# Empty gather entries spread over rows, and stores of totals with their targets loaded ahead

## The diff under test

In the table of gather entries an empty entry now holds four times its partition number (0, 4, ..., 508) in place of 0; `lane` holds minus four times the partition. SyncE reads the targets of a whole piece of totals into registers, then waits for the totals in groups of four (before: for the whole piece) and issues the stores of a group.

```diff
+STORED_EACH = 4
...
-        link(V.tensor_tensor(dst[:, :], dst[:, :], ok[:, :], ALU.mult))
-        link(V.tensor_copy(table[:, :, 1], dst[:, :]))
+        link(V.scalar_tensor_tensor(out=dst[:, :], in0=dst[:, :], scalar=lane[:, 0:1], in1=ok[:, :], op0=ALU.add, op1=ALU.mult))
+        link(V.tensor_scalar(table[:, :, 1], dst[:, :], lane[:, 0:1], None, ALU.subtract))
...
-        for o in range(WINDOWS):
-            if o % HEADS == 0:
-                sp.wait_ge(self.totalled, min(o + HEADS, WINDOWS))
-            at = sp.value_load(self.target[0:1, o:o + 1], min_val=0, max_val=BLOCKS_C - 1)
-            k, n = divmod(o, HEADS)
+        for k in range(HEAD_PIECES):
+            first, last = k * HEADS, min((k + 1) * HEADS, WINDOWS)
             h = (T + k) % 2
-            sp.dma_start(self.dram[:, ds(at, 1), :], self.totals[:, h, n:n + 1, :]).then_inc(self.heads_stored[h], 16)
+            if k == 0:
+                sp.wait_ge(self.totalled, 1)
+            targets = [sp.value_load(self.target[0:1, o:o + 1], min_val=0, max_val=BLOCKS_C - 1) for o in range(first, last)]
+            for n, at in enumerate(targets):
+                if n % STORED_EACH == 0:
+                    sp.wait_ge(self.totalled, min(first + n + STORED_EACH, last))
+                sp.dma_start(self.dram[:, ds(at, 1), :], self.totals[:, h, n:n + 1, :]).then_inc(self.heads_stored[h], 16)
```

## What the kernel has to compute

```python
def _L0_gnn_ref(x, weight, adj_val, edge_row, edge_col):
    support = jnp.matmul(x, weight)
    msgs = adj_val[:, None] * support[edge_col]
    out = jax.ops.segment_sum(msgs, edge_row, num_segments=x.shape[0])
    return out
...
x = x + _L0_gnn_ref(_layernorm(x, axis=-1), L0_gnn_weight, edge_weight, src, dst)
x = x + _L0_ffn_ref(...)
x = x + _L1_gnn_ref(_layernorm(x, axis=-1), edge_index, ...)
x = x + _L1_ffn_ref(...)
```

## Baseline

| what | value |
|---|---|
| median of three runs | 2002.96 us (2000.27 to 2004.45) |
| profiled execution: time, span | 2005.28 us, 2003.5 us |
| granted TensorE clock, mean of the span | 0.876 of full speed |
| TensorE busy | 1478.2 us (74%) |
| VectorE busy | 1094.2 us (55%) |
| GpSimd busy | 620.2 us (31%) |
| gathers of `support` (L1080), GpSimd busy | 440, 419.6 us |
| idle time of TensorE before the sums (L1155) | 110.7 us, 101.7 of it until a gather's DMA |

### Its profile

One profiled execution on the slowest core, in us unless ns is written; L12 is line 12 of the kernel. 1 busy time (PEld: TensorE's weight loads), 2 busy tenths in 40 slices (PEclk: granted clock), 3 DMA queues, 4 the chain that ended last, 5 costly groups with the idle time before them and its releaser, 6 DMA issues. The chain is left out here.

```text
span 2003.5 us, 35600 instructions
## 1 busy us (share of the span) xinstructions
PE 1478.2 (74%) x9520; PEld 1145.9 (57%) x9527; DVE 1094.2 (55%) x2238; ACT 660.3 (33%) x1716; POOL 620.2 (31%) x639
## 2 busy tenths in 40 slices
PE   0155325777777777756799999998289989969997
PEld 0033213655555545525699999997255544638996
DVE  8999988888887998955311111111730211452455
ACT  3344411555555222202244444443020100024443
POOL 0143204777777777734122222221000000000000
PEclk9955656899999998965799999999699999869999
DMA  4000002555555455551788888884625173000000
GB/s 124 0 16 23 26 1 76 169 169 172 170 170 171 127 132 136 134 69 65 278 319 318 311 321 318 310 316 170 188 92 205 65 230 115 0 24 25 14 26 26
DMA packets 103482, 281.64 MB, mean 141 GB/s; under 512 B 46054, under 2 KB 60520, under 8 KB 88313
## 3 DMA queue, kind: packets, MB, share of 16 engines
q1 hardware_dynamic: 76842, 208.19, 29.7%
q0 software_dynamic: 26560, 72.49, 13.1%
HBM read 234.37 MB, written 46.24 MB: 140 GB/s over the span
## 5 line engine op out<-in xcount | busy, mean ns | idle before, releaser
L1080 POOL DMA_INDIRECT g0a_got<-support,g0a_idx x440 | 419.6, 954 | 174.8 <-issue 129.5
L1155 PE MATMUL psum<-g0a_got,g0a_hot 128*125 128x256 f32 x880 | 256.9, 422 | 110.7 <-DMA g0a_got<-support,g0a_idx 101.7
L1155 PEld LDWEIGHTS psum<-g0a_got,g0a_hot 128*125 128x125 f32 x880 | 156.0, 197 | 194.5 <-DMA g0a_got<-support,g0a_idx 135.3
L2297 ACT ACTIVATE f0e_hidden<-psum,f_bias 128x128 f32<-128x128 f32 x448 | 160.2, 368 | 188.9 <-PE psum L2319 162.3
L2319 PE MATMUL psum<-f0e_rows_t,f0e_weights 128*128 128x128 f32 x1792 | 215.2, 278 | 9.1 <-ACT f0e_hidden L2297 8.0
L2319 PEld LDWEIGHTS psum<-f0e_rows_t,f0e_weights 128*128 128x128 f32 x1792 | 212.7, 194 | 14.4 <-issue 10.8
L1067 ACT ACTIVATE g0a_hot<-g0a_match,g0a_by 128x125 f32<-128x125 bf16 x440 | 132.2, 385 | 219.8 <-DVE g0a_match L1099 214.0
L2332 PE MATMUL psum<-f0e_weights,f0e_hidden 128*128 128x256 f32 x896 | 202.7, 379 | 0.0
L1806 PE MATMUL psum<-g1s_blocks,g_split 125*128 125x500 f16 (+1 forms) x875 | 180.3, 357 | 5.9 <-DVE g_split L1538 5.4
L2332 PEld LDWEIGHTS psum<-f0e_weights,f0e_hidden 128*128 128x128 f32 x896 | 165.9, 190 | 20.2
L2268 DVE TENSOR_SCALAR f0e_rows_t<-psum,f_gain,f_shift 128x128 f32<-128x128 f32 x112 | 40.8, 406 | 207.6 <-PE psum L2306 207.6
(11 more groups left out here) (425 smaller groups left out, 2244.9 us busy)
## 6 DMA issues: line engine op xcount, KB each, us to landing
f0e_weights<-in_f_w SPq DMA_DIRECT2D x112, 1024.0 KB, 5.0
g1s_blocks<-counts SPq DMA_DIRECT2D x45, 800.0 KB, 4.2
counts<-g1n_blocks SPq DMA_DIRECT2D x25, 800.0 KB
g0a_got<-support,g0a_idx POOLq DMA_INDIRECT x440, 3.0
counts<-g1n_totals SPq DMA_DIRECT2D x196, 32.0 KB
f0e_weights<-backs SPq DMA_DIRECT2D x5, 1120.0 KB
x_now<-in_x SPq DMA_DIRECT2D x1, 3125.0 KB
support<-g_support SPq DMA_DIRECT2D x5, 625.0 KB
```

The lines of the kernel that those rows point to most:

```text
L1080: nc.gpsimd.indirect_dma_start(out=got[:, h * H + k, :], out_offset=None, in_=values, in_offset=bass.IndirectOffsetOnAxis(ap=idx[:, h, k:k ...
L1155: mm = nc.tensor.matmul(ps[b], hot[:, k, :], got[:, k, :], start=(e == 0), stop=(e == 1))
L2297: nc.scalar.activation(hidden[:, h, :], ps_h[h % 4], ACT.Gelu, bias=bias1[:, ds(e * HC + h, 1)]).then_inc(gelu_done, 1)
```

## On the chip

Run time went down by 0.79%.

The changed kernel takes 1988.06 us (median of 6 runs, 1985.68 to 1988.89) against 2002.68 us for the kernel before beside it (1995.69 to 2004.45): 14.6 us less by these medians. The measured ratio, which is not simply their quotient, is 0.9921, 95% interval 0.9905 to 0.9937: by it the gain is 12.6 to 19.0 us. The profiled execution's span is 1986.8 us (2003.5 before, so 16.7 us less between the two traces), at a granted clock of 0.875 (0.876 before).

A forecast was written before the change was run, and what follows sets the result against it. GpSimd's gathers, one every 1.25 us, were taken to pace the aggregation, unchanged; only its end moves, to near 880 us in place of 893.5. So 13 us off 2002.96 gives 1990 us, range 1985 to 1998.

The forecast's parts named there:

- The stores end last: At the aggregation's end, SyncE's chain of stores, 1.2 us each, finishes last, at about 891.2 us against VectorE's 886.0.
- The slow gathers come from many reads of one row: Last dozen or so gathers, wholly empty, read one row 128 times; spread, they land at the usual pace, last sum near 877.
- The last store follows the last total by 2 to 4 us: At the aggregation's end, with targets loaded ahead, only SyncE's issue of about 0.45 us a store follows the totals.
- The last totals come 3 to 4 us earlier: At the aggregation's end, the last totals, whose products queue on TensorE behind the gathers' sums, come 3 to 4 us earlier.
- VectorE ends the part: With both halves, VectorE ends near 879 us and the aggregation near 880 in place of 893.5.
- The store half alone uncovers 5 to 7 us: Loading targets ahead, taken alone, uncovers TensorE and VectorE, which end at 886.0: 5 to 7 us.
- What follows moves with it: The parts after the aggregation start earlier with its end: 13 us off 2002.96 gives 1990.
- The way to the other side: Stores in bursts of four crowd out gathers, holding GpSimd about 1 us in each of 18 pieces: near 2008; slower 0.04.

## Looking back

### Why the prediction was right, and where a step was off

The change was forecast at 1990 us (1985 to 1998), faster; it took 1988.06 us, 14.6 us less than the kernel before (ratio 0.9921, interval 0.9905 to 0.9937). Both mechanisms held; that the sum came out so close is in part luck, as told below.

**The main cause.** The aggregation ended in two chains that ran side by side, and its barrier waits for both: the sums of the last gathers, which were slow since their empty entries all read one row, and the stores of totals, which SyncE issued one by one behind the totals. The change shortens both. The start of the next part in the four combinations, in us of the span:

| empty entries | stores as before | stores changed |
|---|---|---|
| all on row 0 | 894.54 | 889.13 |
| spread over rows | 890.10 | 880.27 |

Alone, the halves bring 4.4 and 5.4 us, together 14.3: either one uncovers the other chain. These are one trace each. In timed runs the spreading alone gave a ratio of 0.9975 (0.9961 to 0.9988), the store half alone 0.9969 (0.9954 to 0.9984), so 0.25% and 0.31% against 0.79% together: the same picture, but the surplus of 0.23% is not clear of these intervals by itself.

**The stores end last: right.** With the spread rows alone VectorE was done at 877.4 us, and the next part began only at 890.10, after a last store issued at 886.5.

**The slow gathers come from many reads of one row: right.** With empty entries on row 0 the landings that the trace tells among the last gathers grew from 4.9 to 11.6 us; spread, they stayed between 2.9 and 3.4. With all of them on row 2000, and the stores changed, they were slow again (5.6 to 10.9): VectorE ended at 886.7 us where the changed kernel has 877.0, and the kernel took 1996.79 us. That late stores crowded the gathers out is ruled out: with the stores as before and the rows spread, the median landing was 3.2 us. That the last dozen or so gathers are wholly empty fits: a count over edges drawn as the reference draws them leaves 7 of the 220 pairs, so 14 gathers, without an edge, and the first slow landing that the trace tells is that of the 13th gather from the last.

**The last store follows the last total by 2 to 4 us: wrong in size.** It followed by 7.5 us (876.65 against 869.2). The step took the loads of the targets to be done before the totals. In the middle of the stage that held: in pieces 8 to 15 of the 18 the last store left 1.5 to 2.2 us behind the last total. But in this trace SyncE begins the loads of the last piece only behind the last store of the piece before, and the last piece's totals were done 5.6 us after those of the piece before (869.2 against 863.6), where pieces otherwise come 12.5 us apart. The loads of `g1n_target` from 866.5 to 873 us in the changed kernel, by line (count, ns min/median/max, first and last start):

```profile
L1263 SPq TENSOR_LOAD <-g1n_target x9: 261/267/274, 866.7 to 871.1; - x9
L1263 SPq FUSED_REGOPS  x9: 147/147/152, 867.0 to 871.4; - x9
```

and the totals and their stores over the whole kernel:

```profile
L1334 DVE SCALAR_TENSOR_TENSOR g1n_totals<-g1n_totals,g_keys,psum x198: 334/345/350, 655.6 to 868.8; 128x128 f16<-128x128 f16 x198
L1267 SPq DMA_DIRECT2D counts<-g1n_totals x196: 332/332/1519, 663.0 to 876.3; - x196
```

Nine loads, 0.55 us apart ((871.1 - 866.7) / 8), fill SyncE until 871.6, when all totals have been done for 2.4 us; the nine stores then leave 0.56 us apart (the estimate was 0.45). A store still costs SyncE about 1.1 us, in two runs in place of one. What loading ahead brings is that the loads fall into the pause of the totals, which come within 5.6 to 7 us of a piece's 12.5 (from 845.67 to 851.23 us in one, from 856.54 to 863.56 in the next); the last piece has no such pause. With each load put back just ahead of its store, and the waits in fours kept, a store took 1.14 us. At that pace a piece of 11 takes 12.5 us, as long as the 10 gathers of 1.25 us that pace it, so SyncE can't catch up: in the same middle pieces its last store left 7.6 to 8.7 us behind the last total, at the end 13.1, and the next part began 6.0 us later, at 886.25. The Trainium skill (DMA: Bandwidth & Descriptors, "Latency and other measured facts") gives some 600 ns as the floor of a `tensor_load` and says that the compiler unrolls it four times by default to spread that cost. In this trace's run of nine such a load takes 0.27 us and the next comes 0.55 us after it began, so it costs somewhat less, and the measurement decides.

**The last totals come 3 to 4 us earlier: too little.** They came 5.6 us earlier (869.2 for 874.8), mostly since their products no longer queue behind slow sums: with the rows spread alone they were done at 870.0. The stores have a part in it: with the stores changed alone they were done at 873.4, without the 1.45 us for which VectorE had waited for earlier stores to land.

**VectorE ends the part: wrong, and the sum came out by luck.** The forecast had the stores out of the way and VectorE done near 879 us, so that the part ends 13.5 us earlier. VectorE was done 2 us sooner, at 877.0, but the stores still ended the part: the last one had landed at about 878.4 us (876.65 and the 1.7 us that SyncE waited for it), and VectorE waited 3.31 us for the next part, where it waited 1.90 with the stores changed alone, whose end VectorE sets. The errors nearly cancel, and the next part began 14.27 us earlier (880.27 for 894.54).

**The store half alone uncovers 5 to 7 us: right**, 5.4 us by the trace. **What follows moves with it: right.** From that start to the end of the span it took 1106.5 us against 1109.0 before.

**The way to the other side, bursts of four that crowd out the gathers, did not come.** From 600 to 840 us the median landing stayed 2.8 us, and GpSimd issued its last gather at 870.99 us against 871.39.

### What to carry to other kernels

Give empty entries of a gather different valid rows: padding that reads one row for all partitions cost 3.8 times the DMA time here from 860 to 880 us (83.6% of the DMA engines' time against 22.0% for the same 528 packets), and it showed at a stage's end, where whole gathers are padding. Where a barrier ends a stage, list every chain that reaches it, queues of stores among them, and price each with the others already shortened: here two fixes worth 4.4 and 5.4 us alone were worth 14.3 together in the traces. Loading ahead on an in-order queue helps as far as the loads fall into a pause of what the stores wait for; count the queue's work per round against the round. Here the last store of a piece then followed the last total by about 2 us in place of 8, but by 7.5 at the end, where the pause was missing.

### What the runs showed of the hardware that was not expected

A gather whose reads all go to one row keeps the DMA engines busy longer for the same packets and bytes. From 860 to 880 us the gathers' 528 packets (1.44 MB) took 83.6% of the 16 DMA engines' time with row 0, 507 ns each on average (0.836 x 16 x 20 us / 528), and 22.0% when spread, 133 ns each. With row 2000 for all, 518 packets took 86.4%, 534 ns each. Over the longer stretch from 830 to 890 us, most of whose gathers are not slow, it is 295 ns with row 0, 298 with row 2000 and 144 when spread.

That held up other traffic: with the stores early but the empty entries on row 0, SyncE waited 6.2 us for the landing of its last store, issued while the gathers were slow, and 5.8 us with them on row 2000; with spread rows it was 1.0 to 1.7 us, and 1.4 in the kernel before, whose last store left after the slow gathers had landed.

How few distinct rows are enough, and which part of the memory path serves reads of one row slowly, was not tried and stays open.
